# Attention and FFN on eight cores: the queries' 1/rms applied in the minimum instead of the rotation, with new orders of work

## The edit

The rotation of unit 2 and later no longer multiplies by 1/rms: it is two operations over the whole bank. 1/rms, which stands with a row of the unit on each partition, is stored to DRAM and read back with a row of the score tile (head and row) on each partition, and is the scale of the operation that adds the mask and takes the minimum. The lists of all engines are put in another order, and FFN and key pieces in other turns.

```diff
-    middle = {4: ("T", 2), 8: ("T", 3), 9: ("U", 0), 10: ("U", 1), 11: ("G", 2), 12: ("U", 3), 15: ("D", 0)}
-    end = {9: ("G", 0), 10: ("G", 1), 11: ("U", 2), 12: ("G", 3)}
+    middle = {7: ("T", 3), 9: ("U", 0), 10: ("U", 1), 11: ("U", 2), 12: ("U", 3), 15: ("D", 0)}
+    end = {3: ("T", 2), 9: ("G", 0), 10: ("G", 1), 11: ("G", 2), 12: ("G", 3)}
...
+            def spread_scales(u):                       # SyncE
+                k = u % NS                              # NS = 4
+                sp.wait_ge(q_pow, u + 1)
...
+                sp.dma_start(rstd_bounce[k], q_rstd[:, k]).then_inc(q_bounced[k], 16)
+                sp.wait_ge(q_bounced[k], 16 * ((u - RT) // NS + 1))
+                if u >= NS:
+                    sp.wait_ge(min_done[1], u - NS + 1)
+                for h in range(HU):
+                    rows = rstd_bounce[k].rearrange("(i r) h -> h r i", r=G)[h]
+                    sp.dma_start(q_scale[h * G:(h + 1) * G, k], rows, allow_slow_non_contiguous=True).then_inc(q_spread[k], 16)
...
-            load_wq(1)
             load_wf(0)
-            load_wq(2)
             load_wf(1)
             load_wo(0)
+            load_wq(1)
+            load_wo(1)
             load_wf(2)
+            load_wq(2)
             load_wq(3)
             load_wf(3)
-            load_wo(1)
+            spread_scales(2)
             load_own()
+            spread_scales(3)
...
+                spread_scales(t + 4)                    # end of SyncE's turn t
...
             def body(t):                                # TensorE
                 scores(t + 1, 3)
-                transposes(t, 0)
                 scores(t + 1, 2)
                 scores(t + 1, 0)
+                transposes(t, 0)
                 transposes(t, 1)
+                q_transposes(t + 2)
                 weighted_values(t - 1)
-                q_transposes(t + 2)
+                transposes(t, 2)
                 scores(t + 1, 1)
-                transposes(t, 2)
                 out_proj(t - 2)
...
                 if u >= 2:                              # VectorE, q_rotate
+                    dve.wait_ge(qT_ready, u - 1)
+                    bank = q_bank(u)[:].rearrange("p (h a d) -> p h a d", h=HU, a=2)
...
+                    dve.tensor_tensor(a, bank, c, ALU.mult)
+                    dve.tensor_tensor(b, bank[:, :, ::-1], s, ALU.mult).then_inc(q_rope, 1)
+                    return
...
+                if n >= RT:                             # VectorE, masked_min
+                    dve.wait_ge(q_spread[n % NS], 64 * ((n - RT) // NS + 1))
+                    scale = q_scale[:, n % NS, i:i + 1]
-                                         scale=1.0, scalar=NO_MIN, op0=ALU.add, op1=ALU.min,
+                                         scale=scale, scalar=NO_MIN, op0=ALU.add, op1=ALU.min,
...
             def body(t):                                # VectorE
+                masked_min(t + 1, 3)
                 q_mean_square(t + 3)
-                masked_min(t + 1, 3)
                 q_rotate(t + 3)
                 masked_min(t + 1, 2)
-                q_low(t + 2)
                 masked_min(t + 1, 0)
...
+                q_low(t + 2)
+                masked_min(t + 1, 1)
                 inverse(t + 1, 0)
-                masked_min(t + 1, 1)
```

More of the change, by code:

```diff
@@ L63, in build @@
     NG = FC // 2
+    NS = 4
     assert P_ == P and D == P and NWF == 12 and C == 256 and NB == 4 and KV == 4 and R == 8 * G and RT == 2 and CC == 2 and F == 1024 and NP == 16
@@ L150, in build @@
         q_meansq = sb("q_meansq", [P, 2, HU])
-        q_rstd = sb("q_rstd", [P, 2, HU])
+        q_rstd = sb("q_rstd", [P, NS, HU])
+        q_scale = sb("q_scale", [P, NS, NB])
         exp_bias = sb("exp_bias", [P, 2, NB])
@@ L215, in build @@
         v_ready, v_copied = sem("v_ready"), sem("v_copied")
+        q_bounced, q_spread = sems("q_bounced", NS), sems("q_spread", NS)
         q_ready, q_rope, q_sq, q_ms, q_pow = sem("q_ready"), sem("q_rope"), sem("q_sq"), sem("q_ms"), sem("q_pow")
@@ L281, in wf_target @@
             return wl8[:, (i - 8) * 2:(i - 8) * 2 + 2].rearrange("p k n -> p (k n)")
+        rstd_bounce = nc.dram_tensor("rstd_bounce", (NS, P, HU), F32).ap()
         block = ctx.enter_context(nc.Block())
@@ L304, in load_wf @@
                 sp.dma_start(wf_raw[:, i % WFR], wf[:, i]).then_inc(wf_in[i % WFR], 16)
+            def spread_scales(u):
+                if not RT <= u < NU:
+                    return
+                k = u % NS
+                sp.wait_ge(q_pow, u + 1)
+                if u >= RT + NS:
+                    sp.wait_ge(q_spread[k], 64 * ((u - RT) // NS))
+                sp.dma_start(rstd_bounce[k], q_rstd[:, k]).then_inc(q_bounced[k], 16)
[5 more added lines that the diff above has]
+                    sp.dma_start(q_scale[h * G:(h + 1) * G, k], rows, allow_slow_non_contiguous=True).then_inc(q_spread[k], 16)
             def load_own():
@@ L583, in _ @@
             q_transposes(1)
+            scores(0, 1)
             q_proj(2)
-            scores(0, 1)
+            scores(1, 3)
             k_proj(2)
-            scores(1, 3)
+            q_proj(3)
             scores(1, 2)
             scores(1, 0)
-            q_proj(3)
             k_transposes(1)
@@ L594, in _ @@
             transposes(0, 0)
+            k_proj(3)
             q_transposes(2)
-            k_proj(3)
             transposes(0, 1)
+            q_proj(4)
             transposes(0, 2)
-            q_proj(4)
             def body(t):
                 scores(t + 1, 3)
-                transposes(t, 0)
                 scores(t + 1, 2)
                 scores(t + 1, 0)
+                transposes(t, 0)
                 transposes(t, 1)
+                q_transposes(t + 2)
                 weighted_values(t - 1)
-                q_transposes(t + 2)
+                transposes(t, 2)
                 scores(t + 1, 1)
-                transposes(t, 2)
                 out_proj(t - 2)
@@ L617, in late_body @@
                 scores(t + 1, 3)
+                scores(t + 1, 2)
                 transposes(t, 0)
-                scores(t + 1, 2)
                 scores(t + 1, 0)
+                q_transposes(t + 2)
+                part(middle.get(t))
                 transposes(t, 1)
+                part(end.get(t))
                 weighted_values(t - 1)
-                q_transposes(t + 2)
+                transposes(t, 2)
                 scores(t + 1, 1)
-                transposes(t, 2)
                 out_proj(t - 2)
-                part(middle.get(t))
-                part(end.get(t))
             for t in range(1, LATE):
@@ L635, in _ @@
             weighted_values(n - 1)
+            out_proj(n - 2)
             transposes(n, 0)
             transposes(n, 1)
-            out_proj(n - 2)
+            ffn_down(0)
             transposes(n, 2)
-            ffn_down(0)
+            out_proj(n - 1)
             ffn_down(1)
             weighted_values(n)
-            out_proj(n - 1)
             out_proj(n)
@@ L730, in q_rotate @@
                     dve.wait_ge(q_tables_made, 1)
-                dve.wait_ge(q_pow, u + 1)
                 if u >= 2:
                     dve.wait_ge(qT_ready, u - 1)
+                    bank = q_bank(u)[:].rearrange("p (h a d) -> p h a d", h=HU, a=2)
+                    a, b = (t[:, u % 2].rearrange("p (h a d) -> p h a d", h=HU, a=2) for t in (rope_a, rope_b))
+                    c, s = (t[:, u % RT].rearrange("p (a d) -> p a d", a=2).unsqueeze(1).broadcast_to([P, HU, 2, D // 2]) for t in (cq, sq))
+                    dve.tensor_tensor(a, bank, c, ALU.mult)
+                    dve.tensor_tensor(b, bank[:, :, ::-1], s, ALU.mult).then_inc(q_rope, 1)
+                    return
+                dve.wait_ge(q_pow, u + 1)
                 for h in range(HU):
                     at = slice(h * D, (h + 1) * D)
-                    src, rstd = q_bank(u)[:, at], q_rstd[:, u % 2, h:h + 1]
+                    src, rstd = q_bank(u)[:, at], q_rstd[:, u, h:h + 1]
                     dve.scalar_tensor_tensor(rope_a[:, u % 2, at], src, rstd, cq[:, u % RT], ALU.mult, ALU.mult)
@@ L778, in masked_min @@
                     dve.wait_ge(pT_ready[(1, 2, 1, 0)[i]], n - 1)
+                scale = 1.0
+                if n >= RT:
+                    dve.wait_ge(q_spread[n % NS], 64 * ((n - RT) // NS + 1))
+                    scale = q_scale[:, n % NS, i:i + 1]
                 dve.tensor_tensor_reduce(probs[:, r, cols(n, i)], bank_s[i % 2][:, part_of_bank(n, i)], maskf[:, S - w:S],
-                                         scale=1.0, scalar=NO_MIN, op0=ALU.add, op1=ALU.min,
+                                         scale=scale, scalar=NO_MIN, op0=ALU.add, op1=ALU.min,
                                          accum_out=exp_bias[:, r, column(i)]).then_inc(min_done[i], 1)
@@ L863, in _ @@
             dve.wait_ge(eps_made, 2)
+            query_tables()
             k_mean_square(0)
-            query_tables()
             k_rotate(0)
@@ L869, in _ @@
```

(104 more changed lines are left out.)

## The program it belongs to

```python
xn = layernorm(x)                                  # x: 4 x 512 x 256
q, k, v = heads(xn @ Wq), heads(xn @ Wk), heads(xn @ Wv)   # 32, 4 and 4 heads of 128
q, k = rope(rms_norm(q, q_norm_w)), rope(rms_norm(k, k_norm_w))
scores = where(causal, q @ k.T * 128 ** -0.5, min)         # 8 query heads share a key head
attn = softmax(scores) @ v
# fp8 (e4m3) operands in the FFN, F = 1024
ffn = q8(gelu(q8(xn) @ q8(Wg[0])) * (q8(xn) @ q8(Wg[1]))) @ q8(Wl)
out = x + attn @ Wo + ffn
```

## Baseline

| what | value |
|---|---|
| time, median of 3 runs | 201.32 us (201.15 to 202.56) |
| the profiled execution | 202.7 us, span of its slowest core 200.9 us |
| spans of the 8 cores | 195.9 to 200.9 us |
| TensorE busy | 175.7 us, 87% |
| VectorE, ScalarE, GpSimd busy | 138.6, 124.6, 121.9 us |
| moved by DMA | 14.47 MB in 5810 packets, most of it before 45 us |

### Profiler output for the unedited kernel

The page is one execution under the profiler, slowest core; times in us unless marked ns, Lnnn a source line. Parts: engine busy times, 40 slices in busy tenths (PEclk is TensorE's granted clock), DMA queues, the critical chain, the costliest instruction groups (busy, mean ns, idle before and its releaser), DMA issues.

```text
span 200.9 us, 3514 instructions; the slowest of 8 cores (195.9 to 200.9 us)
## 1 busy us (share of the span) xinstructions
PE 175.7 (87%) x961; PEld 138.9 (69%) x961; DVE 138.6 (69%) x460; ACT 124.6 (62%) x438; POOL 121.9 (61%) x142
## 2 busy tenths in 40 slices
PE   7399699499989989999989899989998939987993
PEld 2195698399767767888866688767776818765862
DVE  1646877846848985968598867848469899495502
ACT  2036658479696577689774759777767582828320
POOL 1302664777786799697877978776858668170000
PEclk9859999979999999999999999999999996999999
DMA  5990847002000404050404041040003000030001
GB/s 110 268 297 24 287 118 228 0 18 90 0 0 0 151 14 150 7 160 0 157 7 153 3 157 49 4 130 32 2 0 108 0 0 0 2 103 2 3 0 52
DMA packets 5810, 14.47 MB, mean 72 GB/s; under 512 B 672, under 2 KB 1568, under 8 KB 5792
## 3 DMA queue, kind: packets, MB, share of 16 engines
q1 hardware_dynamic: 5504, 13.86, 22.6%
q10 hardware_dynamic: 288, 0.39, 0.6%
HBM read 13.99 MB, written 0.26 MB: 71 GB/s over the span
## 4 chain that ended last, share of the span: by engine, by line
DVE 28%; PE 23%; POOL 22%; issue 12%; ACT 11%; DMA 3%; DVEq 0%; ACTq 0%; POOLq 0%
POOL probs L1220 9%; POOL q_rstd L1207 6%; PE bank_o L505 5%; DVE rope_b L740 5%; ACT probs L1031 5%; DVE rope_a L739 4%; DVE probs L779 4%; POOL wf_raw L1224 4%; DMA x_sb<-in_x 3%; PE bank_t L381 3%; PE bank_t L488 3%; PE bank_y L520 2%; DVE k_b L713 2%; DVE k_a L712 2%; POOL k_rstd L1194 1%
## 5 line engine op out<-in xcount | busy, mean ns | idle before, releaser
L1031 ACT ACTIVATE probs<-probs,exp_bias 128x448 f32<-128x448 f32 (+3 forms) x64 | 34.2, 536 | 35.1 <-DVE exp_bias L779 35.0
L1220 POOL TENSOR_SCALAR probs<-probs,inv_sum 128x448 f32<-128x448 f32 (+7 forms) x60 | 37.9, 643 | 18.2 <-DVE inv_sum L791 18.2
L505 PE MATMUL bank_o<-pT,v_sb 128*128 128x512 f32 (+3 forms) x128 | 37.2, 434 | 1.1 <-ACT pT L1043 1.1
L505 PEld LDWEIGHTS bank_o<-pT,v_sb 128*128 128x128 f32 x128 | 23.1, 190 | 14.2 <-issue 9.2
L520 PE MATMUL bank_y<-wo_sb,oT 128*128 128x256 f32 x128 | 30.3, 380 | 0.6 <-DVE y_sb L850 0.6
L1213 POOL TENSOR_TENSOR rope_a<-rope_a,rope_b 128x512 f32<-128x512 f32 x15 | 19.3, 1284 | 15.9 <-DVE rope_b L740 15.9
L739 DVE SCALAR_TENSOR_TENSOR rope_a<-bank_q,q_rstd,cq 128x128 f32<-128x128 f32 x56 | 19.3, 344 | 13.9 <-POOL q_rstd L1207 13.9
L779 DVE CUSTOM_DVE_ANT_0 probs<-bank_s,maskf 128x448 f32<-128x448 f32 (+3 forms) x64 | 28.3, 449 | 0.8 <-PE bank_s L347 0.8
L1043 ACT ACTIVATE pT<-bank_t 128x512 f32<-128x512 f32 (+1 forms) x48 | 24.8, 519 | 2.6 <-PE bank_t L488 2.6
L488 PE MATMUL bank_t<-given,probs 128*128 128x128 f32 x160 | 25.5, 276 | 0.0
L520 PEld LDWEIGHTS bank_y<-wo_sb,oT 128*128 128x128 f32 x128 | 23.1, 190 | 3.4 <-issue 1.0
(11 more groups left out here) (129 smaller groups left out, 362.5 us busy)
## 6 DMA issues: line engine op xcount, KB each, us to landing
wq_raw<-in_wq SPq DMA_DIRECT2D x8, 512.0 KB, 4.8
wo_sb<-in_wo SPq DMA_DIRECT2D x8, 512.0 KB, 3.9
wf_raw<-in_wf SPq DMA_DIRECT2D x12, 256.0 KB, 3.3
wv_sb<-in_wv SPq DMA_DIRECT2D x1, 512.0 KB, 10.3
given<-in_tables SPq DMA_DIRECT2D x1, 384.0 KB, 7.2
wk_sb<-in_wk SPq DMA_DIRECT2D x1, 384.0 KB, 11.0
x_sb<-in_x ACTq DMA_DIRECT2D x1, 256.0 KB, 5.8
x_sb<-in_x SPq DMA_DIRECT2D x1, 256.0 KB, 5.6
```

The source lines that it names most:

```text
L505: mm = pe.matmul(bank_o[:, j * P:NB * P], v_sb[:, j, g], p_keys(r, j), start=(j == 0), stop=(j == NB - 1))
L1031: act.activation(p, p, ACT.Exp, bias=exp_bias[:, n % 2, column(i)], scale=-1.0, accum_out=row_sum[:, n % 2, column(i)]).then_inc(exp_done[ ...
L1220: pool.tensor_scalar(p, p, inv_sum[:, n % 2, column(i)], 1.0, ALU.mult, ALU.mult).then_inc(probs_ready[i], 1)
```

## On the chip

Faster: a run takes 6.8% less time than it did.

| | before | after |
|---|---|---|
| median | 201.6 us | 187.85 us (187.01 to 189.3, 4 runs) |
| ratio | 1 | 0.9316, 95% interval 0.9229 to 0.9403 |
| slowest core's span | 200.9 us | 185.2 us |
| TensorE busy, the same 961 matmuls | 175.7 us | 169.6 us |
| VectorE, ScalarE, GpSimd busy | 138.6, 124.6, 121.9 us | 125.8, 122.2, 122.8 us |

The account below looks back on a forecast made before the run. The prediction took TensorE, held up by a 9.0 us loop across engines, to set the pace from 60 to 190 us. Half its idle time there, about 3 + 3 = 6 us, off 201.3 gave 195.3 us, range 190.5 to 201.0 us.

Parts of the forecast that it names:

- The loop as the bound: From 60 to 190 us, power, rotation, minimum and normalisation hold up TensorE, 9.0 us a turn; the change cuts this loop.
- The sum: Half of TensorE's idle time, 60 to 160 and 160 to 190 us, about 3 + 3 = 6 us, off 201.3.
- Idle time as the ceiling: What can be won is TensorE's idle time: 6.1 us from 60 to 160 us, 6.2 us from 160 to 190.
- The shorter rotation: On VectorE, two operations of 128x512 at 0.7 us each replace eight pieces, about 1 us less per unit.
- The hidden latency of the scales: Store and four small loads of 1/rms, asked for about two turns before the minimum needs them, have their latency hidden.
- The way to the other side: Query weights' second block behind 1 MB of loads, scale loads late: start slips, minimum waits, about 204 us; slower chance 0.10.

## Looking back

### Why the prediction was wrong in its size

The main cause of the gain is one wait that is gone. Before, the rotation of the queries on VectorE waited for a power on GpSimd, and that power stood behind the normalisation, which needs the minimum behind the rotation: a loop of 9.0 us per turn. With that wait alone put back into the changed kernel, all new orders and loads kept, it took 202.52 us, 0.9998 (0.9965 to 1.0031) of the kernel before, in place of 187.85 us.

How much the cut gives depends on the orders around it; "cut" is the whole change of the rotation, the scales and the minimum:

| | rotation waits for the power | rotation doesn't wait (the cut) |
|---|---|---|
| old orders | 202.0 us (1/rms in eight pieces) | 196.05 us |
| new orders | 202.52 us (two operations), 212.78 us (1/rms in eight pieces) | 187.85 us |

- **The loop as the bound: right.** The forecast said that the turn is held by power, rotation, minimum and normalisation, and that the change cuts it. After the change the chain that ended last runs from 81 to 92 us through TensorE, GpSimd's share of the whole chain has gone from 22% to 3%, and the wait for the power from 13.9 to 1.2 us.
- **The sum: wrong, the step that failed.** The forecast took half of TensorE's idle time from 60 to 190 us, 6 us, gave the new orders of the turns no term of their own, and left the start and the end as they were but for a microsecond or two. Measured on the slowest cores, the stretch from the first to the last product with the values became 11.8 us shorter, and start and end together 3.9 us. The term that is missing is the new orders: the cut in the old orders gave 6.0 us (202.0 to 196.05), and the new orders on top of it about 8 us more (196.05 to 187.85), though without the cut they gave nothing (202.52 us, with the wait alone) or cost 10.8 us (212.78 us, with the old rotation whole). They also made the loop longer where it was left: 10.0 us a turn with the wait put back, as GpSimd's 1.24 us for the query weights then stand ahead of the power. That the cut alone gave the 6 us of the forecast is luck: the half was a choice that no row gives, and by the spans of the profiled cores only 3.9 us of its gain lay between the first and the last product, 4.3 us ahead of them.
- **Idle time as the ceiling: wrong as a bound.** The forecast spoke of the idle time as what can be won. Busy time fell too, from 175.7 to 169.6 us for the same 961 matmuls. Part of that is the clock: the mean granted clock of the slowest core rose from 0.966 to 0.991, and the stretch before that ran at 0.94 (160 to 190 us) is at 1.00 after. It is not all of it: on cores 2 and 3, whose granted clock was 0.991 both times, TensorE's busy time still fell by 3.4 and 3.3 us (172.9 to 169.5, 171.3 to 168.0). What those come from was not isolated. The Trainium skill ("Trainium Kernel Development and Optimization", section "Performance Expectations") calls matmul busy time a bad measure of the distance to the limit, because matmuls are pipelined, and the busy share of weight loads a good one. The trace agrees on the first: the same matmuls were busy 6.1 us less, and the weight loads only 1.7 us less (138.9 to 137.2 us).
- **The shorter rotation: right in length, wrong in what it is worth.** The forecast counted on about 1 us less per unit on VectorE. The estimate of 0.7 us for an operation of 128x512 measured 680 ns. But with the rotation in eight pieces and no wait the kernel took 186.65 us, so the saved VectorE time gave nothing once the loop was open, in the new orders.
- **The hidden latency of the scales: wrong at the start, and in part later.** The forecast expected the store and the four small loads to be hidden, as they are asked for two turns ahead. They came late in three places on the profiled core, 8.5 us of VectorE's waiting in all, and from 39.21 to 57.8 us the chain that ended last runs through two of these round trips, with stores of 5.06 and 5.50 us. With the second block of query weights loaded in its old place the waits fell to 0.4 us.
- **The way to the other side: real, but smaller than the gain.** The forecast named the late load of the second block of query weights as what could make the kernel slower. ScalarE did wait 6.7 us for it. The first product with the values still began earlier than in the kernel before (48.41 and 50.70 us), but with that load alone in its old place it began at 45.25 us and the changed kernel took 181.37 us: the new place of this load costs 6.5 us of the gain.

What stays open is which of the new orders give the 8 us. Against the cut in the old orders (span 193.0 us), the changed kernel with the load in its old place (span 179.3 us) gains 4.8 us in the turn from the 12th to the 13th product, 3.2 us over the eight turns before it, and 5.7 us in the rest, so the gain is spread. One line of it was tried alone, the earlier copy of the middle FFN piece out of PSUM: that turn became 3.4 us shorter on core 1, the next one 2.3 us longer, and the time stayed at 195.54 us. VectorE's block of six FFN operations took 5.1 us there and 3.7 us in the changed kernel; why was not tried.

### What to carry to other kernels

Look in the chain of waits for a loop that comes round once per turn through several in-order engines, and price a change that cuts it apart from one that reorders: here the cut gave 6 us in the old orders, putting its wait back took away over 14 us in the new ones, and the reordering was worth nothing without the cut. Before moving work off an engine, ask whether the wait or the work is on the path: in the new orders the wait was worth all of the gain, the shorter work nothing. Follow the first loads by the operation that waits for them, since one load moved behind others cost 6.5 us, and do the same for a round trip through DRAM: here two of them held the start.

### What the runs showed of the hardware

- Storing 2 KB of scales to DRAM took 5.1 us from issue to landing in the median of the changed kernel, 3.2 us with the load in its old place and 2.5 us in the old orders; each load of 0.5 KB back took 2.0, 2.1 and 3.0 us. The first round trip of the changed kernel shows the issues on SyncE's queue:

```profile
39.21 0.33 SPq L319 DMA_DIRECT2D rstd_bounce<-q_rstd  x1
44.29 1.75 SPq L325 DMA_DIRECT2D q_scale<-rstd_bounce  x4
```

  From the store's issue to the end of the loads' issue are 46.04 - 39.21 = 6.8 us, for 2 KB. Why the store's time differs so between runs was not tried.
- After TensorE had stood for 2.7 us (the cut in the old orders, core 1), the granted clock was 0.50 from 155 to 160 us: a matmul of 448 columns took 0.57 us there, and 0.36 us in the run whose wait at that place was 0.7 us, at a granted clock of 1.00.
- The rotation's piece of 128 columns took 343 ns with a factor from memory (the rotation of the kernel before, in the new orders) and 279 ns with a constant one (the changed kernel with eight pieces).
